# Row maxima of attention scores over three pieces of 512 keys and one of 66, in 13 steps a group instead of 16

**Profiler page.** One profiled execution on the slowest core, in us unless ns is written; L12 is line 12 of the kernel. 1 busy time (PEld: TensorE's weight loads), 2 busy tenths in 40 slices (PEclk: granted clock), 3 DMA queues, 4 the chain that ended last, 5 costly groups with the idle time before them and its releaser, 6 DMA issues.

```text
span 824.8 us, 19913 instructions
## 1 busy us (share of the span) xinstructions
PE 815.3 (99%) x6682; PEld 467.3 (57%) x6682; DVE 650.7 (79%) x861; ACT 554.4 (67%) x1031; POOL 110.7 (13%) x271
## 2 busy tenths in 40 slices
PE   8999999999999999999999999999999999999998
PEld 7988777544444444444444444444444458888886
DVE  3545577699999999999999999999999988533434
ACT  4655334488888889888888888888888963311111
POOL 3800100212000200200200200200120402000000
PEclk9999999999999999999999999999999999999999
DMA  9998564242322332233223222322330030000101
GB/s 321 342 273 229 178 194 141 77 117 62 81 62 61 66 88 60 47 89 78 48 61 87 66 61 63 90 58 51 84 68 25 27 125 14 1 0 1 52 0 52
DMA packets 56277, 74.23 MB, mean 90 GB/s; under 512 B 14109, under 2 KB 38173, under 8 KB 56241
## 3 DMA queue, kind: packets, MB, share of 16 engines
q1 hardware_dynamic: 49824, 61.16, 28.2%
q10 hardware_dynamic: 6417, 12.59, 4.7%
HBM read 56.02 MB, written 17.70 MB: 89 GB/s over the span
## 4 chain that ended last, share of the span: by engine, by line
PE 94%; DVE 2%; DMA 2%; ACT 1%; issue 0%; POOL 0%; SPq 0%; ACTq 0%; POOLq 0%
PE psum L1073 28%; PE psum L103 25%; PE psum L1034 18%; PE psum L1054 16%; PE psum L401 3%; DMA tok<-in_ctx_dram 1%; PE psum L414 1%; PE psum L1107 1%; DMA k_parts<-outlo 1%; ACT probs L1159 1%; PE psum L497 1%; PE psum L503 0%; PE psum L1572 0%; PE psum L1323 0%; DVE res L1645 0%
## 5 line engine op out<-in xcount | busy, mean ns | idle before, releaser
L1190 DVE TENSOR_REDUCE piece_max<-psum 128x2 f32<-128x804 f32 x512 | 488.0, 993 | 36.4 <-PE psum L1034 32.7
L1126 ACT ACTIVATE probs<-psum 128x512 f32<-128x512 f32 x790 | 425.8, 597 | 56.9 <-PE psum L1054 37.2
L1073 PE MATMUL psum<-probs,vg 128*32 128x256 f32 (+1 forms) x3328 | 264.4, 391 | 0.6 <-ACT probs L1159 0.5
L1034 PE MATMUL psum<-ks,qs 48*128 48x402 f32 x1024 | 214.1, 400 | 0.7 <-DVE piece_max L1190 0.4
L1054 PE MATMUL psum<-qs,ks 50*128 50x512 f32 x790 | 182.0, 430 | 0.0
L1034 PEld LDWEIGHTS psum<-ks,qs 48*128 48x128 f32 x1024 | 96.9, 183 | 109.6 <-issue 71.2
L1073 PEld LDWEIGHTS psum<-probs,vg 128*32 128x32 f32 (+1 forms) x3328 | 65.6, 108 | 117.0 <-ACT probs L1126 96.4
L1054 PEld LDWEIGHTS psum<-qs,ks 50*128 50x128 f32 x790 | 90.2, 180 | 66.7 <-ACT probs L1126 64.1
L843 POOL COPY vg<-v 128x192 f32 (+1 forms) x64 | 15.2, 268 | 319.0 <-PE psum L1073 318.8
L615 DVE TENSOR_TENSOR tokTlo<-psum,tokThi 128x512 fp32r<-128x512 f32 (+1 forms) x60 | 37.6, 667 | 22.6 <-ACT tokThi L520 22.5
L520 ACT ACTIVATE tokThi<-psum 128x512 fp32r<-128x512 f32 (+1 forms) x60 | 32.0, 586 | 30.5 <-PE psum L401 30.3
(11 more groups left out here) (157 smaller groups left out, 744.6 us busy)
## 6 DMA issues: line engine op xcount, KB each, us to landing
ks<-k_parts SPq DMA_DIRECT2D x64, 200.1 KB, 3.7
tok<-in_ctx_dram ACTq DMA_DIRECT2D x10, 1024.0 KB, 6.1
ks<-k_parts SPq DMA_DIRECT2D x64, 100.1 KB, 3.5
qs<-q_parts SPq DMA_DIRECT2D x64, 64.0 KB, 3.1
raw_pv<-pv SPq DMA_DIRECT2D x32, 128.0 KB, 2.5
k_parts<-outhi SPq DMA_DIRECT2D x12, 256.0 KB, 2.1
k_parts<-outlo SPq DMA_DIRECT2D x12, 256.0 KB, 2.6
q_parts<-outhi SPq DMA_DIRECT2D x8, 256.0 KB, 3.6
```

The source lines that it names most:

```text
L1034: mm = pe.matmul(bank[:, half, 0:PIECE], qs[i % FOUR][rows, P * j:P * (j + 1)], ks[i % FOUR][rows, STARTS[piece]:STARTS[piece] + PIECE], s ...
L1073: mm = pe.matmul(pv_bank[32 * j:32 * (j + 1), :], vg[i % 2][0:keys(t), t, :], probs[s % FOUR][0:keys(t), S * j:S * (j + 1)], start=t == 0, ...
L1126: nc.scalar.activation(probs[s % FOUR][0:keys(t), HALF * half:HALF * (half + 1)], score_bank[n % HALVES % 3][0:keys(t), :], ACT.Exp, scale ...
L1190: nc.vector.tensor_reduce(both[:, :, step:step + 1], bank[:, :, 0:PIECE], AX.X, ALU.max).then_inc(rows_free, 1)
```

**Old kernel.**

- profiled execution: 826.56 us, span 824.8 us
- TensorE, matmul / weight load: busy 815.3 us (99%) / 467.3 us (57%)
- VectorE: busy 650.7 us (79%)
- ScalarE: busy 554.4 us (67%)
- from 220 to 640 us: TensorE 420.00, VectorE 400.69, ScalarE 369.54 of 420 us
- granted TensorE clock: 1.00 throughout
- chain that ended last: TensorE 94%: L1073 28%, L103 25%, L1034 18%, L1054 16%
- DMA: 74.23 MB, mean 90 GB/s

**Task.**

```python
x = x + attention(layernorm(x), ctx, ctx)      # x 4 x 256 x 512, ctx 4 x 1601 x 512
x = x + experts(layernorm(x))                  # 16 experts, two per token
# attention: 32 query heads on 8 key/value heads, head size 16
scores = einsum('bhqd,bhkd->bhqk', q, k) * 16 ** -0.5
probs = softmax(scores)                        # exp(scores - max over the 1601 keys) / sum
out = einsum('bhqk,bhkd->bhqd', probs, v) @ Wo
```

**Patch.** A piece is 512 keys, and the rest is 66 (one key is taken twice: 3 x 512 + 66 = 1602). A group has 12 steps with 512 columns a half and a thirteenth with the 66 keys of all four query blocks of each half, written side by side in the two banks (8 matmuls of 66 columns) and reduced by one instruction. By the formula of the places each slot gets one step, behind its scores. Early steps are 23, and their places follow; the pair of banks alternates across groups.

```diff
-PIECE = 402
-STARTS = [min(i * (PIECE - 2), SK - PIECE) for i in range(PIECES)]
+PIECE = 512
+REST = SK - (PIECES - 1) * PIECE + 1
 UNITS = NQ * PIECES
-PAIRS = UNITS // 2
+FULL = UNITS // 2 // PIECES * (PIECES - 1)
+PAIRS = FULL + 1
...
-                                                        for hook in ((1, 3, 5, 7) if n < N_JOBS - 1 else (1, 3, 4, 5))]
+                                                        for hook in ((1, 4, 7) if n < N_JOBS - 1 else (1, 3, 4, 5))]
...
-        for half in range(2):
-            j, piece, half = piece_of(2 * step + half)
-            rows = slice(ROWS * half, ROWS * half + KROWS)
-            mm = pe.matmul(bank[:, half, 0:PIECE], qs[i % FOUR][rows, P * j:P * (j + 1)],
-                           ks[i % FOUR][rows, STARTS[piece]:STARTS[piece] + PIECE], start=True, stop=True)
+        for j, at, lo, size in pieces_of(step):
+            for half in range(2):
+                rows = slice(ROWS * half, ROWS * half + KROWS)
+                mm = pe.matmul(bank[:, half, at:at + size], qs[i % FOUR][rows, P * j:P * (j + 1)],
+                               ks[i % FOUR][rows, lo:lo + size], start=True, stop=True)
         mm.then_inc(rows_ready, 1)
+
+    def pieces_of(step):
+
+        if step < FULL:
+            j, piece = divmod(step, PIECES - 1)
+            return [(j, 0, PIECE * piece, PIECE)]
+        return [(j, REST * j, SK - REST, REST) for j in range(NQ // 2)]
...
-        rows_of_pe(pe, g, i, step, row_bank[step % 2],
+        rows_of_pe(pe, g, i, step, row_bank[(PAIRS * i + step) % 2],
...
-        nc.vector.tensor_reduce(both[:, :, step:step + 1], bank[:, :, 0:PIECE], AX.X, ALU.max).then_inc(rows_free, 1)
+        if step < FULL:
+            j, piece = divmod(step, PIECES - 1)
+            nc.vector.tensor_reduce(both[:, :, PIECES * j + piece:PIECES * j + piece + 1], bank[:, :, :], AX.X, ALU.max
+                                    ).then_inc(rows_free, 1)
+        else:
+            nc.vector.tensor_reduce(both[:, :, PIECES - 1::PIECES],
+                                    bank[:, :, 0:NQ // 2 * REST].rearrange("p h (j n) -> p h j n", n=REST), AX.X,
+                                    ALU.max).then_inc(rows_free, 1)
```

More of the change, by code:

```diff
@@ L817, in wide_bank @@
         return k.bank[:, (4, 6, 0)[(TILES * i + t - WIDE_FROM) % 3]:, :][:, 0:2, :]
-    def piece_of(step):
-        j, piece = divmod(step // 2, PIECES)
-        return j, piece, step % 2
     def stage1_done(engine):
@@ L1197, in rows_step_dve @@
         else:
-            rows_of_dve(dve, g, i, step, index(g, step), row_bank[step % 2])
+            rows_of_dve(dve, g, i, step, index(g, step), row_bank[(PAIRS * i + step) % 2])
     def vector(dve):
```

**Forecast.** TensorE, busy all the time from 220 to 640 us, was taken as the bound. Per group +0.6 us, -0.55 us and 0.5 against 0.18 us were summed to +0.3 us, over about 30 groups +9 to +10 us: 835.5 us, range 825 to 844.

**Effect.** Slower: a run takes 1.7% more time than it did.

After the change the kernel takes 842.49 us (median of 6 runs, 836.25 to 865.43), before it 826.46 us (median of 6). The ratio is 1.017, with a 95% interval of 1.0137 to 1.0203: slower. The runs scatter far more than before, and time goes with the granted TensorE clock: 836.25 us at a mean clock of 1.000, 840.37 at 0.994, 841.64 at 0.994, 843.33 at 0.991, 845.57 at 0.988, 865.43 at 0.960 (the last, by far the slowest, is left out of the ratio). The profile is of the run of 840.37 us; its span is 838.6 us, against 824.8 us.

The account below looks back on a forecast made before the run.

Parts of the forecast that it names:

- columns stay nearly equal: TensorE in attention: twelve slots grow 0.05 us each, +0.6 us a group; three second steps go, -0.55 us.
- the short step costs about 0.5 us: TensorE, once a group: four pairs of 66-column matmuls, each with its own weights, about 0.5 us against 0.18 us.
- ScalarE is not the limit: Attention slots: when ScalarE lags it does five exponentials in 2.55 us, about 1.0 us a slot.
- a reduction of 1,024 elements fits a slot: VectorE in attention: about 1.18 us for 1,024 elements, within a slot, and 15.2 us a group.
- the early steps are worth little: Outside the attention groups: early steps fall from 28 to 23 with the same columns, worth little.
- The rival: Attention slots: wider steps hide behind weight loads and waits, vanished second steps gained outright, 820 us; faster by over 0.2%: 0.16.

**Why the prediction came near in sum, and which of its terms were wrong.**

The forecast was 835.5 us (825 to 844), 9 us slower than before; measured were 842.49 us against 826.46 us, 16 us slower, near the upper end of the range. The main cause is that the change gives TensorE, which bounds the kernel, no less to do and shapes it worse: at a clock of 1.0 the changed kernel takes about 836 us (its one run at that clock 836.25 us; 836.11 us with idle time filled), 9.7 us more, as four groups of attention take 66.30 us instead of 64.95. The forecast describes this part, and its 9 us stand against these 9.7 us. The other 6.4 us of the median go with a lower clock at the start of attention, for which the forecast had no term.

- The step that columns stay nearly equal, that wider steps add 0.05 us each and second steps in a slot give back 0.18 us, is right: one-step slots went from 1.184 to 1.232 us in twelve slots (+0.58 us a group), and three second steps of 0.185 us went (-0.55 us). The Trainium skill, "TensorE: Matmul & The Clock Gate", Part 2, says that matmuls issued back to back are N cycles apart, N being the columns; for 110 more columns at 2.4 GHz that gives an estimate of 0.046 us, and for 402 columns one of 0.168 us. The trace agrees, with 0.05 us and 0.185 us for a whole pair, if the two halves of a pair are taken to pass side by side.
- The step that the short step costs about 0.5 us against 0.18 us for the one that it replaces, +0.3 us, has the direction right and the size too high. The slot with four pairs of 66 columns takes 1.365 us, against 1.185 us with one pair of 402 and 0.99 us with no row step at all (the slots at the end of attention, where none are left): 0.37 against 0.19 us, so +0.18 us a group. It was sized by single transpositions; why four pairs cost less than these suggest was not tried.
- The step that ScalarE is not the limit, as it does two exponentials in about 1.0 us, is wrong in two slots of every group, and nothing stands for it in the sum. When a group is finished, ScalarE copies its P V result (0.39 us) and then does five exponentials in a row (2.55 us), while the scores wait for one of them. These two slots took 2.78 us before, with three row steps in them, and 2.83 us after, with two: ScalarE sets them, and the second step in the kernel before was free. Cutting that step to 16 columns left the two slots at 2.77 us; cutting the copy in the changed kernel to 16 of 256 columns (0.18 us, the rest of the result left at a constant) took them to 2.64 us and four groups from 66.3 to 65.6 us. So the change gave up a hidden step, +0.13 us a group.
- That the sum came near is in part luck. The oversized short step (+0.14 us) and the hidden step left out (0.13 us) cancel; and the terms as they stand, 0.6 - 0.55 + 0.32, make 0.37 us a group and 11 us in all, not the 0.3 us and 9 to 10 us that were written down. Measured are 0.34 us a group.
- The step that a reduction of 1,024 elements fits a slot is right: 1.22 us (1.18 us were forecast), VectorE's idle time before it 33.9 us against 36.4 us before, and 0.9 us of TensorE's idle time put down to it.
- The step that the early steps are worth little is right in itself (attention starts 0.9 us sooner), but the forecast took the granted clock for given. It fell in five of six runs of the changed kernel. In the profiled one it stood at 0.50 for about 10 us, and slots took 2.16 us instead of 1.235: the 13 slots from the first product with V on took 20.6 us, and 16.2 us when the clock held, 4.4 us. Of the other runs only the mean clock is known, not where it was low.
- Why the clock falls. Waits for wider reductions in the projections are not the reason: with the early steps moved apart so that TensorE had no gap from 145 to 155 us, the time was 843.53 us and the clock fell in three of four runs; with such waits put into the kernel before it held in eight of eight, 828.82 us. What the runs point to is the stretch in which TensorE is short of work between the stages, just before the first product with V: no row step ahead of the first scores of the loop, an idle 0.52 us until the first exponentials, and one row step instead of two in the first slot. Four unused matmuls put into that idle time kept the clock at 0.999 or 1.0 in four of four runs, and the time was 836.11 us. The share of busy time alone does not sort the runs. Of the 5 us from 155 to 160 us TensorE was busy 4.48 us where the clock fell and 4.92 us with the idle time filled; but it held at 4.47 us in the kernel before with wider early steps, and at 4.48 us in the one run with the copy cut, and it fell at 4.71 us in the one run of the kernel before with two steps of a group cut, one of them the second step of the first slot. The clock falls in the kernel before too, only more rarely: of 26 further runs of it five had a clock of 0.987 to 0.992 and took 831.4 to 835.5 us. Why one run falls and the next does not, and what ends the fall, stays open.
- The rival, that wider steps hide behind loads and waits of their slot and the kernel gets to 820 us, fails: nothing hid in the ordinary slots (+0.05 us each).

**What to carry to other kernels.**

Count on the bounding engine what a new shape costs in pieces, not in columns alone: four pairs of 66 columns cost as much as two pairs of 402. Extra steps are cheapest in the slots where the bounding engine waits for another one anyway, so before evening them out look at which slots those are; here the row step moved ahead of the scores got back 0.36 us of the 1.35 us lost in four groups. Taking work off the bounding engine need not pay either: with two row steps of a group cut in the kernel before, four groups took 64.87 instead of 64.95 us, as by the timeline ScalarE's exponentials then held the next slot. And when times scatter, set them against the granted clock, and look at what TensorE did in the few microseconds before it fell.

**What the runs showed of the hardware that was not expected.**

- The granted clock fell to 0.50 though TensorE's longest idle time in the 5 us before was 0.52 us in one kernel and 0.29 us in another, and stayed there while it was busy all the time: about 7 us in one run, 10 us in another, 20 us (160 to 180.5 us) in a third.
- Whether it falls differs from run to run of one kernel: in three of ten with the row steps ahead of the scores, in five of six with them behind.
- With four matmuls without use, 0.7 us of TensorE time, the kernel was 6.4 us faster in the median.
- The eight matmuls of the short step take 0.53 us behind the scores and 0.63 us ahead of them; with the pair of 512 columns it is 0.40 and 0.50 us.
